# A sparse-expert layer: first load after five tiles, gates moved behind the returns, four blocks kept on chip

### What is the reference?

```python
# x: (4, 512, 128) float32; 8 experts, 2 per token, 128 -> 512 -> 128
x = x + layernorm(x_n + gate * circ_corr(decay_matrix @ circ_conv(x_n, bind), unbind))   # x_n = layernorm(x)
xt = layernorm(x).reshape(-1, 128)                                 # 2048 tokens
top_p, top_i = top_k(softmax(xt @ router_w), 2)
out = zeros_like(xt)
for e in range(8):
    gate_e = sum(where(top_i == e, top_p, 0.0), axis=-1)
    out = out + gate_e[:, None] * (gelu(xt @ w1[e]) @ w2[e])
x = x + layernorm(out.reshape(x.shape))
```

### What was edited?

- Blocks may be loaded after 5, 6, 7, 8, 12 and 16 dispatched tiles (before: 6, 8, 12 and 16), so the first load takes 3 blocks in place of 5. The table of the early blocks is built from four phases in place of two.
- The gate no longer travels with a row (130 to 129 words); evictions are plain copies, and dispatching does not wait for gates. The exponentials of all rows are computed once by VectorE, as a polynomial, in steps between the evictions from block 18 on; before, ScalarE took them in four calls. The GELU table is loaded at the start.
- The rows are gated after they have been read back: one product for each 4-tile piece, and per tile for tiles 12 and 13.
- Four blocks (35 to 38) are kept in place of two (37 and 38); they go to tiles 14 and 15 by one-hot products, and the rows of these tiles that were sent are added on PE by identity products. Blocks 37 and 38 are evicted by VectorE.
- Eight tiles are finished before tiles 8 to 11 are put together (before: twelve were put together first). ScalarE normalizes tiles 8 to 13; tiles 14 and 15 are finished and stored together.
- ScalarE's layernorm of tiles 8 to 15 moves to later blocks.

```diff
-ROW = D + 2
-ADDR, GATE = D, D + 1
+ROW = D + 1
+ADDR = D
...
-EARLY_PHASES = (6, 8, 12)
+EARLY_PHASES = (5, 6, 7, 8, 12)
 LATE_PHASES = (8, 12, 14, 15, 16)
-LISTED = (2, 3)
+LISTED = (4, 5)
...
-READY_TILES = (6, 8, 12, 16)
-READY_STEPS = (full_blocks(6), FIRSTS[1], FIRSTS[2], BLOCKS)
-
-
-
+READY_TILES = (5, 6, 7, 8, 12, 16)
+READY_STEPS = tuple(full_blocks(tiles) for tiles in READY_TILES[:-1]) + (BLOCKS,)
...
+KEPT_TILES = (TILES - 2, TILES - 1)
+SENT = blocks_before(KEPT_TILES[0])
+KEPT = tuple(range(SENT, BLOCKS))
...
-EVICT_ACT = tuple(range(0, 9)) + tuple(range(30, BLOCKS))
-EVICT_DVE = tuple(range(9, 30))
+BY_ACT = ((8, 12), (12, 14))
+KEPT_PIECE = len(PIECES) - 1
+assert blocks_before(12) >= FIRSTS[2] + E and SENT >= blocks_before(12) and KEPT_TILES == tuple(range(*PIECES[-1]))
+
+
+def kept_tiles(i):
+    return [t for t in KEPT_TILES if i < blocks_before(t + 1)]
+
+
+def kept_blocks(t):
+    return [i for i in KEPT if t in kept_tiles(i)]
+
+
+EVICT_ACT = tuple(range(0, 9)) + tuple(range(30, BLOCKS - 2))
+EVICT_DVE = tuple(range(9, 30)) + (BLOCKS - 2, BLOCKS - 1)
...
-NORMED_AT = ((2, 1, 0), (3, 0, 4), (3, 1, 5))
-GATED_SEQS = 3
+NORMED_AT = ((2, 0, 0), (2, 1, 1), (3, 0, 6), (3, 1, 7))
+EXP_FROM = 18
...
+            for i in range(4):
+                found = rows_at(block_row, range(READY_STEPS[i - 1] if i else 0, READY_STEPS[i]))
+                wait_dispatched(i)
+                load_blocks(found)
...
                 pool.wait_ge(slots_done, s + 1)
-                if s < GATED_SEQS:
-                    pool.wait_ge(gates_done, K * (s + 1))
...
+            for first, end in PIECES[2:]:
                 one_over_std(3, first, end)
+                if (first, end) in BY_ACT:
+                    pool.wait_ge(rstd_done[3], PIECES.index((first, end)) - 1)
+                    pool.tensor_tensor(out=shift4[:, first:end], in0=neg_mean3[:, first:end],
+                                       in1=rstd[3][:, first:end], op=ALU.mult).then_inc(shift4_done, 1)
...
             act.activation(dtmp[:, 0:1], scalars[:, 1:2], ACT.Exp, scale=-1.0).then_inc(dexp_done, 1)
+            act.activation(warm[:], scalars[:, 0:1], ACT.Gelu_apprx_tanh)
...
-            exps(2)
-            normed(2, 0)
             rows_out(0)
             rows_out(1)
-            act.activation(warm[:], scalars[:, 0:1], ACT.Gelu_apprx_tanh)
...
-            exps(SEQS - 1)
-            for i, (first, end) in enumerate(PIECES[:EARLY_PIECES]):
+            for i, (first, end) in enumerate(PIECES[:2]):
                 act.wait_ge(out_done, i + 1)
                 s, c = divmod(first, CHUNKS)
                 act.dma_start(out_tiles[s][:, c:c + end - first, :], done[:, first:end, :]).then_inc(stored, 16)
+
+            def normed_back(i):
+
+                first, end = BY_ACT[i]
+                act.wait_ge(shift4_done, i + 1)
+                act.wait_ge(rstd_done[3], i + 1)
+                for t in range(first, end):
+                    act.activation(ffn[:, t, :], ff[:, t, :], ACT.Identity, bias=shift4[:, t:t + 1],
+                                   scale=rstd[3][:, t:t + 1]).then_inc(normed_by_act, 1)
+
+            normed_back(0)
+            act.wait_ge(gates_done, 1)
+            for t in KEPT_TILES:
+                act.wait_ge(sel_mm[t], 1)
+                act.activation(yk[:, t, 0:D], sel_banks[t][0], ACT.Copy, scale=gate[:, t, 0:1]) \
+                    .then_inc(kept_gated, 1)
+            normed_back(1)
...
+            def to_tokens(i):
+
+                pe.wait_ge(sel_done, KEPT.index(i) + 1)
+                wait_y(pe, i)
+                for t in kept_tiles(i):
+                    blocks = kept_blocks(t)
+                    for k in range(K):
+                        pe.matmul(sel_banks[t][k], sel[i, t][:, k, :], y[i][:], start=i == blocks[0], stop=False)
...
+                if i == BLOCKS - 2:
+                    for kept in KEPT[:-2]:
+                        to_tokens(kept)
                 down(i, e)
-            pe.wait_ge(sel_done, len(KEPT))
-            for n, i in enumerate(KEPT):
-                wait_y(pe, i)
+            for i in KEPT[-2:]:
+                to_tokens(i)
+            pe.wait_ge(yk_loaded[KEPT_PIECE], 16)
+            for t in KEPT_TILES:
                 for k in range(K):
-                    mm = pe.matmul(sel_ps[k], sel[n][:, k, :], y[i][:], start=n == 0, stop=n == len(KEPT) - 1)
-            mm.then_inc(sel_mm, 1)
+                    mm = pe.matmul(sel_banks[t][k], ident, yk[:, t, D * k:D * (k + 1)], start=False, stop=True)
+                mm.then_inc(sel_mm[t], 1)
...
+            def gates():
+
+
+                flat = ldr[:].rearrange("p s c e -> p (s c e)")
+                passed(steps[0])
+                at = then(dve.tensor_scalar(exp_z, flat, LOG2E, -126.0, ALU.mult, ALU.max))
+                yield
+                passed(at)
+                at = then(dve.tensor_scalar(exp_k, exp_z, ROUNDING, ROUNDING, ALU.add, ALU.subtract))
...
+                for n, part in enumerate((720, 120, 24, 6, 2, 1)):
+                    passed(at)
+                    at = then(dve.scalar_tensor_tensor(out=exp_q[(n + 1) % 2], in0=exp_q[n % 2],
+                                                       scalar=1.0 / part, in1=exp_r[0], op0=ALU.add, op1=ALU.mult))
+                    yield
...
+                dve.tensor_tensor(out=gate[:], in0=ex[:, :, 0:K], in1=einv[:].unsqueeze(2).broadcast_to([P, TILES, K]),
+                                  op=ALU.mult).then_inc(gates_done, 1)
...
-            run(exponents(SEQS - 1))
 
             dve.wait_ge(table_done[2], 2)
             fetched = W1_BY_ACT + W1_AHEAD
-            for i in EVICT_DVE:
+            exponentials = gates()
+            def evict(i):
+
+                dve.wait_ge(down_mm, i + 1)
+                dve.tensor_copy(y[i][:], y_ps[i % 2][:, 0:D]).then_inc(y_by_dve, 1)
+
+            for i in EVICT_DVE[:-2]:
                 for k in range(fetched, min(fetched + 2, i + W1_DEEP, BLOCKS)):
                     fetch(k)
                     fetched = k + 1
-                dve.wait_ge(down_mm, i + 1)
-                dve.tensor_scalar(y[i][:], y_ps[i % 2][:, 0:D], xg[i][:, GATE:GATE + 1], None, ALU.mult) \
-                    .then_inc(y_by_dve, 1)
+                if i >= EXP_FROM:
+                    next(exponentials, None)
+                    next(exponentials, None)
+                evict(i)
             assert fetched == BLOCKS
-            for n, i in enumerate(KEPT):
+            run(exponentials)
+            dve.wait_ge(gates_done, 1)
+            for i in KEPT:
                 dve.wait_ge(xg_loaded[i], 16)
-                dve.tensor_tensor(out=sel[n][:], in0=last_addr[:], op=ALU.is_equal,
-                                  in1=xg[i][:, ADDR:ADDR + 1].bitcast(I32).unsqueeze(2).broadcast_to([P, K, P])) \
-                    .then_inc(sel_done, 1)
+                for t in kept_tiles(i):
+                    one = dve.tensor_tensor(
+                        out=sel[i, t], in0=last_addr[:, t - KEPT_TILES[0], :, :], op=ALU.is_equal,
+                        in1=xg[i][:, ADDR:ADDR + 1].bitcast(I32).unsqueeze(2).broadcast_to([P, K, P]))
+                one.then_inc(sel_done, 1)
...
+                pair = yk[:, first:end, :].rearrange("p t (k d) -> p t k d", k=K)
+                dve.tensor_tensor(out=pair, in0=pair, op=ALU.mult,
+                                  in1=gate[:, first:end, :].unsqueeze(3).broadcast_to([P, end - first, K, D])) \
+                    .then_inc(yk_gated, end - first)
+                dve.wait_ge(yk_gated, end)
                 dve.tensor_tensor(out=ff[:, first:end, :], in0=yk[:, first:end, 0:D], in1=yk[:, first:end, D:2 * D],
                                   op=ALU.add).then_inc(ff_done, end - first)
...
+            def kept_together(t):
+
+                dve.wait_ge(sel_mm[t], 1)
+                dve.wait_ge(kept_gated, KEPT_TILES.index(t) + 1)
+                dve.scalar_tensor_tensor(out=ff[:, t, :], in0=sel_banks[t][1], scalar=gate[:, t, 1:2],
+                                         in1=yk[:, t, 0:D], op0=ALU.mult, op1=ALU.add).then_inc(ff_done, 1)
+                spread_back(t, t + 1)
...
+            def add_input(i):
+
+                first, end = PIECES[i]
+                dve.wait_ge(x1_fixed, end)
+                dve.tensor_tensor(out=done[:, first:end, :], in0=ffn[:, first:end, :], in1=x1[:, first:end, :],
+                                  op=ALU.add).then_inc(out_done, 1)
+
             def finish(i):
 
-                first, end = STORED[i]
-                if i < EARLY_PIECES:
-                    dve.wait_ge(early_root, 1)
-                else:
-                    dve.wait_ge(rstd_done[3], i + 1 - EARLY_PIECES)
+                first, end = PIECES[i]
                 for t in range(first, end):
                     dve.tensor_scalar(ffn[:, t, :], ff[:, t, :], mv[3][:, t, 0:1], rstd[3][:, t:t + 1],
```

(178 more changed lines are left out.)

41 lines of the change are left out of this document (6 added, 35 removed).

### What did one profiled run look like?

How to read it: one execution, slowest core, us unless ns; L and a number is a source line. 1 busy time by engine, 2 the same in 40 slices (tenths; PEclk the granted TensorE clock), 3 DMA queues, 4 the chain that set the end, 5 groups by cost and what they waited for, 6 DMA issues and landing times.

```text
span 135.4 us, 3478 instructions
## 1 busy us (share of the span) xinstructions
PE 113.6 (84%) x963; PEld 110.9 (82%) x963; DVE 88.5 (65%) x449; ACT 73.3 (54%) x192; POOL 85.0 (63%) x118
## 2 busy tenths in 40 slices
PE   6989998669739799999999999999999999990000
PEld 6989998469739699999999999999999999990000
DVE  0668798998999994489537563225431933899950
ACT  3053639734592985895546556665664556653000
POOL 5954737578777778478777877877876644520510
PEclk9999999999995999999999999999999999999655
DMA  2999990011113451155615464521118515139120
GB/s 22 269 353 407 386 320 16 20 44 61 63 41 96 120 118 64 39 139 143 179 58 147 114 153 122 149 72 44 58 58 212 180 37 198 34 107 273 37 78 0
DMA packets 19105, 17.03 MB, mean 126 GB/s; under 512 B 2368, under 2 KB 15936, under 8 KB 19088
## 3 DMA queue, kind: packets, MB, share of 16 engines
q1 hardware_dynamic: 14976, 11.33, 29.8%
q0 software_dynamic: 2240, 4.56, 10.1%
q10 hardware_dynamic: 1872, 0.92, 2.6%
HBM read 10.07 MB, written 6.73 MB: 124 GB/s over the span
## 4 chain that ended last, share of the span: by engine, by line
PE 58%; DVE 25%; DMA 5%; ACT 4%; issue 4%; DVEq 0%; ACTq 0%
PE ret_ps L776 20%; PE u_ps L764 11%; PE ret_ps L764 11%; PE ret_ps L652 4%; PE ret_ps L687 3%; DVE yk L1277 3%; DMA yk<-returned_dram 3%; DVE st L847 2%; PE u_ps L671 2%; PE ret_ps L685 2%; DMA returned_dram<-y,xg 2%; PE xt_ps L747 2%; PE u_ps L747 2%; DVE st L1202 1%; DVE x L861 1%
## 5 line engine op out<-in xcount | busy, mean ns | idle before, releaser
L527 POOL DMA_INDIRECT returned_dram<-y,xg x37 | 36.0, 972 | 16.2 <-issue 6.7
L776 PE MATMUL ret_ps<-w,hid_t 128*128 x312 | 41.2, 275 | 0.0
L507 POOL DMA_INDIRECT slots_dram<-rows,slot_of x32 | 31.7, 990 | 12.6 <-issue 9.0
L776 PEld LDWEIGHTS ret_ps<-w,hid_t 128*128 128x128 f32 x312 | 38.0, 192 | 0.1
L764 PE MATMUL u_ps<-xg_t,w_now 128*128 128x128 f32 x160 | 21.3, 276 | 0.7 <-ACT xg_t L610 0.7
L764 PE MATMUL ret_ps<-xg_t,w_now 128*128 128x128 f32 x152 | 20.3, 276 | 0.0
L764 PEld LDWEIGHTS u_ps<-xg_t,w_now 128*128 128x128 f32 x160 | 19.5, 192 | 0.9 <-issue 0.9
L1189 DVE TENSOR_SCALAR y<-ret_ps,xg 128x128 f32<-128x128 f32 x21 | 7.3, 350 | 19.2 <-PE ret_ps L776 18.0
L764 PEld LDWEIGHTS ret_ps<-xg_t,w_now 128*128 128x128 f32 x152 | 18.5, 192 | 0.0
L616 ACT ACTIVATE hid_t<-u_ps 128x512 f32<-128x512 f32 x20 | 11.9, 595 | 10.2 <-PE u_ps L764 10.2
L1155 DVE COPY w_now<-w 128x512 f32 x30 | 12.5, 438 | 6.7 <-issue 5.2
(11 more groups left out here) (177 smaller groups left out, 187.3 us busy)
## 6 DMA issues: line engine op xcount, KB each, us to landing
xg<-slots_dram SPq DMA_DIRECT2D x39, 65.0 KB, 2.3
w<-w_dram SPq DMA_DIRECT2D x1, 2048.0 KB, 10.4
yk<-returned_dram SPq DMA_DIRECT2D x3, 512.0 KB, 5.0
x<-x_dram SPq DMA_DIRECT2D x4, 256.0 KB, 5.7
out_dram<-x ACTq DMA_DIRECT2D x3, 256.0 KB, 3.7
returned_dram<-y,xg POOLq DMA_INDIRECT x37, 2.8
slots_dram<-pads SPq DMA_DIRECT2D x8, 65.0 KB
slots_dram<-rows,slot_of POOLq DMA_INDIRECT x32, 2.3
```

The source lines that it names most:

```text
L507: pool.indirect_dma_start(out=slots, out_offset=bass.IndirectOffsetOnAxis(ap=slot_of[:, t, k:k + 1], axis=0), in_=rows[:, t, k, :], in_off ...
L527: pool.indirect_dma_start(out=returned, out_offset=bass.IndirectOffsetOnAxis(ap=xg[i][:, ADDR:ADDR + 1].bitcast(I32), axis=0), in_=y[i][:] ...
L776: mm = pe.matmul(y_ps[i % 2][:, 0:D], hid_t[i % 2][:, c, :], w2[:, bass.ds(e, 1), c, :].rearrange("p a f -> p (a f)"), start=c == 0, stop= ...
```

### How long did it take before?

| | before |
|---|---|
| median time | 138.02 us |
| profiled execution | 137.12 us, span of its records 135.4 us |
| PE / DVE / ACT / POOL busy | 113.6 / 88.5 / 73.3 / 85.0 us |
| the chain that ended last, by engine | PE 58%, DVE 25%, DMA 5%, ACT 4%, issue 4% |
| first up product of the blocks, last down product starts, last VectorE instruction | 45.51, about 119.9, 130.25 us |

### What did the forecast say?

PE's start on the blocks and VectorE's tail behind its last eviction inside the loop set the time. Start 0.8 us sooner, tail 1.0 longer, last store 0.1 to 0.2 more: 0.3 slower, 138.3 us, range 136.9 to 139.5.

### What happened to the run time?

Slower: a run takes 0.81% more time than it did.

| | before | after |
|---|---|---|
| median time, same chips (17 runs each) | 137.37 us | 138.77 us |
| ratio to before, 95% interval | | 1.0081 (1.0058 to 1.0103) |
| profiled execution, span | 137.12, 135.4 us | 138.47, 136.7 us |
| DVE / ACT / POOL busy | 88.5 / 73.3 / 85.0 us | 93.7 / 72.3 / 85.8 us |
| first up product of the blocks | 45.51 us | 43.38 us |

The kernel is 0.81% slower, 1.1 us; this ratio is of the fast runs alone (one of the kernel after, at 141.19 us, was slow), and the medians lie 1.40 us apart. The page of the kernel after gives the shares of the chain of waits by engine: VectorE has grown from 25% to 33%, DMA from 5% to 10%, GpSimd has come in with 8%, and PE has fallen from 58% to 32%.

What follows compares the result with a forecast made beforehand.

Steps and rivals of the forecast that it cites:

- The tail's length: VectorE's chain behind its last eviction inside the loop: 26.4 us against 25.4 before, so 1.0 longer.
- three pieces: VectorE's tail: each piece 3.25 us in place of 2.05 because of its gating, 9.8 us for all.
- the root: VectorE's tail, counted after the pieces: 2.5 us.
- two finishes: VectorE's tail, counted after the root: 3.6 us.
- the rest: VectorE's tail: two evictions, tiles 12 to 15 and waits on ScalarE and GpSimd, estimated at 8.3 us.
- The largest new term: VectorE's tail: gating a piece, twice the elements of the 0.69 addition, about 1.2 to 1.3 us each.
- The shift of the loop: PE starts on the blocks 0.5 to 1.0 us sooner, 0.8, and passes the shift on to VectorE's tail.
- What the tail's start hangs on: VectorE's chain starts at 105.15 us, less the shift, with six one-hot blocks (2.2 us) as its first term.
- The way to the other side: Warm-up keeps full clock; blocks start up to 2.5 us sooner, about 136.6 us; chance of faster overall 0.32.

### Why the direction was right and one term was not

**Main cause.** The tail on VectorE behind the loop sets the end, and in the kernel after it starts late. The work on the returned rows begins at 107.34 in place of 105.81, 1.53 us later, because two things last until then: the load of these rows (it lands at 107.24) and six one-hot comparisons (they end at 107.21). With the last sequence normalized early again and the comparisons made inside the loop, which removes both, the kernel took 136.48 us, 2.3 us less than the kernel after and 1.2% less than the kernel before. So the late start is what turned a small gain into a loss. The gating is the dearest new term of the tail: before, it was made inside the evictions (0.35 us each, where a plain copy takes 0.29), in front of which VectorE waited for PE anyway; now three products stand on the path. With the gating of tiles 0 to 11 left out the kernel took 134.85 us, 3.9 us less. The filled wait (3.98 us before), the new order and ScalarE's part of the normalization pay for that. VectorE ends 0.96 us later, and from there to the end of the span it is 5.2 us in place of 4.9, the last store now holding two tiles.

**The tail's length: right.** The prediction summed the chain from the end of the last eviction in the loop to VectorE's last instruction to 26.4 us, against 25.4 before. The trace has 105.12 to 131.50, 26.4 us, and the terms agree one by one: 2.2 us to the first piece (2.2 forecast), 9.9 for three pieces (9.8), 2.4 for the root (2.5), 3.5 for two finishes (3.6), 8.35 for the rest (8.3). The rest was an estimate without its parts, and 2.4 us of it were waits for ScalarE (1.83) and GpSimd (0.59), so its exactness is partly luck. The largest new term, 1.2 to 1.3 us for a gating product of 128x1024, is 1.19 to 1.25 us in the rows. The Trainium skill, "VectorE: DVE Perf Modes", section on the TRN2 errata, gives (N + 151) / 0.96 ns for an fp32 addition of two tensors; taken for a product of 1024 elements that is an estimate of 1.22 us. The rows agree.

**The shift of the loop: the step that failed.** The prediction took 0.8 us (0.5 to 1.0) off the time for a sooner start on the blocks, because PE "runs block after block and passes any shift on" to VectorE's tail. PE did start sooner, by 2.13 us. Of these, 1.63 are the warm-up at its full clock; in two further kernels in which the warm-up took 4.36 and 4.55 us the first up product came at 44.49 and 44.70, 0.8 to 1.0 us sooner than before, as forecast. But the shift did not reach the tail. In the kernel after it was given back in waits that the old start hid, 0.6 us for VectorE's residual in block 1 and 1.2 us for the load of block 17, and the eviction of block 29 ended at 105.20 against 105.23. In three further kernels 1.2 to 1.9 us went at block 9 in the same way. And where the loop kept its lead, the tail did not: in two kernels that run the same instructions up to block 25, one without the gating products and one with the comparisons inside the loop, the eviction of block 29 ended at 103.57 and 103.56, and VectorE's first piece still began at 107.02 and 107.46, after waits of 1.45 and 3.90 us for the returned rows. GpSimd is behind both: it dispatches 32 times at 1.26 us each and returns 25 blocks at the same pace before those rows can be loaded, and the sequences whose rows it dispatches depend on ScalarE's normalization, which the change had put later. With the first load put back to six tiles the kernel took 138.53 us, the same as with five. The term was worth 0.0 in place of 0.8, and that is the difference between the 0.3 us that were forecast and the 1.1 that were measured.

**What the tail's start hangs on: missed.** The prediction let VectorE's chain start with the comparisons and thought of nothing else that could hold it; this is why the shift seemed to pass on. In fact the load of the returned rows ended in the same tenth of a microsecond as the comparisons. With the last sequence early alone the kernel took 138.49 us, and with the comparisons in the loop alone 139.20, because the other still held the first piece to about 107.4; moved together they gained 2.3 us.

**The way to the other side.** The prediction named one: the warm-up keeps its full clock because the pause ahead of it shrinks, and the time is about 136.6 us. The full clock did come about in the profiled execution (2.92 us), but the pause had grown, from 3.08 to 3.35 us, and this execution took 138.47 us, since the start does not pass on.

**What stays open.** With both edits the median fell by 2.3 us, while the profiled execution shows 1.2 us between the ends of VectorE; the quicker executions of that kernel were not traced. Why the last dispatch of the kernel after took 4.95 us to land, and PE therefore waited for block 17 in that execution and not in others, is not shown. The split of what was given back in the tail between the new order and ScalarE's share was read from the traces and not run.

### What carries over to other kernels?

Before an early start is counted, look for the next thing in line that does not move with it: the load, the buffer, the engine that works at its own pace. When two waits end within a tenth of a microsecond of each other, taking away either shows nothing, and only taking away both tells that they were worth something. Work that rides along in an eviction inside the loop, such as a scale by row, should not be moved behind the loop without counting it there: here three products and their waits, 3.9 us behind the loop, were worth 3.9 us of the time.

### What did the runs show of the hardware?

The granted clock in the last warm-up is not a property of the kernel. The stretch from 39.5 to 45.5 us, columns busy time (instructions) of PE, PEld, DVE, ACT and POOL, then granted clock, DMA share and GB/s, of the kernel before and, second fence, after:

```profile
39.50:45.50 6.00, 5.21 (x34) 4.88 (x35) 5.59 (x43) 3.51 (x10) 4.43 (x5) 0.72 0.42 96
```

```profile
39.50:45.50 6.00, 5.45 (x50) 5.09 (x51) 5.59 (x40) 3.55 (x10) 3.86 (x4) 1.00 0.51 110
```

PE had been idle for 3.08 us ahead of the warm-up before and for 3.35 us after, and it is the longer pause that was followed by the full clock (2.4 GHz; before, the granted clock was 0.50, that is 1.2 GHz, from 41 to 44 us). The five further kernels have the same instructions ahead of it. Three of them had a pause of 3.34 or 3.35 us and then 4.36 to 4.55 us of warm-up; two had 2.92 us, behind pauses of 1.69 and 1.78 us, because an earlier stretch (30 to 32 us, granted clock 0.55 and 0.68) had already run slower and ended later.

A block's return is slow to be seen: in the chain of waits of the kernel after, GpSimd's last needed return and the load behind it take 6.3 us.

```profile
100.98 2.23 DMA returned_dram<-y,xg
103.22 4.02 DMA yk<-returned_dram
```

The Trainium skill, "DMA: Bandwidth & Descriptors", section on the anatomy of a DMA of the gpsimd path, fits 2.0 us and the bytes at 436 GB/s; for the 64 KB of a block that is an estimate of 2.15 us. The 2.23 us lie 4% above it.
